# The node update and the routing to the experts as one stage with fixed lags

## The edit

The two stages become one, `stage_finish`. Every engine runs the same 92 slots, written out without loops. In slot s, PE does the product of tile s, turns tile s-30 and forms the logits of tile s-32; the other engines do their part of earlier tiles at fixed lags, and the work of a group of seven (roots, variance, choice of expert, rows) has fixed slots too. The results of a tile, also the normed rows that are scattered, are kept in that tile's own part of `k.sums`, so the copy of the normed rows (`tn` from `ts`) is gone. The output rows of a group are stored once it has been added, and the first two experts' weights are loaded behind the third and fourth load of `sc`. The experts' buffers lie in `k.sums`. The two old stage functions go. The diff is cut:

```diff
             k.sums = sums.enter_context(nc.sbuf_tensor("sums", [P, NT * CNT], F32))
             stage_sums(k)
-            stage_gnn(k)
-        with ExitStack() as experts:
-            expert_weights(k, experts)
-            stage_route(k)
+            expert_weights(k, sums)
+            stage_finish(k)
...
+def stage_finish(k):
+    nc, t, NT, D, N, W = k.nc, k.t, k.NT, k.D, k.N, k.W
+    X, CAP = k.NEXP, k.CAP
     T = 7
     NG = NT // T
+    GAIN, STATS, NORM = 10, 20, 29
+    SLOTS = NT + NORM + 14
+    assert NG * T == NT and NG >= 5
...
+        tile = k.sums[:, :].rearrange("p (n c) -> p n c", c=CNT)
+        o, o2, tn = tile[:, :, D:2 * D], tile[:, :, 0:D], tile[:, :, 0:W]
+        junk = o2
...
+        def tile_at(slot, lag):
+            return range(max(slot - lag, 0), min(slot - lag + 1, NT))
+        def group_at(slot, lag):
+            q, u = divmod(slot - lag, T)
+            return (q,) if u == 0 and 0 <= q < NG else ()
...
+                n = 0
                 for q in range(NG):
+                    after(sp, with_sc, (q - 1) * T - 1)
+                    sp.dma_start(sc[:, q % 2], k.sctab[q * T * P:(q + 1) * T * P, :].rearrange("(t p) c -> p t c", p=P)).then_inc(sc_in[q % 2], 16)
+                    if q == 1:
+                        for ch in range(2):
+                            sp.dma_start(gw[:, ch, :], t["L0_ffn_gate_w"][ch * P:(ch + 1) * P, :]).then_inc(gate_in, 16)
+                        sp.dma_start(gb[:, :], t["L0_ffn_gate_b"].partition_broadcast(P)).then_inc(gate_in, 16)
+                    if q in (2, 3):
+                        n += load_expert_weights(k, sp, q - 2, q - 2, ahead_in)
+                for q in range(NG):
+                    wait(sp, added, q)
...
+                def add_acc(q):
+                    wait(pool, gained, q)
+                    r, of = k.acc[:, group(q), :], o2[:, group(q), :]
+                    nc.gpsimd.tensor_tensor(r[:, :, 0:MUL], r[:, :, 0:MUL], of[:, :, 0:MUL], ALU.add)
+                    for d in range(3):
+                        v = r[:, :, MUL + d::3]
+                        m = nc.gpsimd.tensor_tensor(v, v, of[:, :, (d + 1) * MUL:(d + 2) * MUL], ALU.add)
+                    m.then_inc(added.sem, 1)
+                for slot in range(SLOTS):
+                    for q in group_at(slot, GAIN + T):
+                        if q < NG - 1:
+                            add_acc(q)
+                    for q in group_at(slot, NORM + 13):
+                        wait(pool, rows_ready, q)
+                        for n in range(q * T, (q + 1) * T):
+                            pool.indirect_dma_start(k.buf, bass.IndirectOffsetOnAxis(ap=rows[:, n:n + 1], axis=0), tn[:, n, :], None)\
+                                .then_inc(scattered, 16)
...
+                def combine(n):
+                    q, u = divmod(n, T)
+                    if u == 0:
+                        dve.wait_ge(sc_in[q % 2], (q // 2 + 1) * 16)
+                    wait(dve, through, n)
+                    nc.vector.scalar_tensor_tensor(out=o[:, n, :], in0=pG[n % 2][:, 0:D], scalar=dn[:, n:n + 1], in1=sc[:, q % 2, u, :],
+                                                   op0=ALU.mult, op1=ALU.add).then_inc(with_sc.sem, 1)
...
+                def inverses(q):
+                    wait(dve, rms_ready, q)
+                    after(dve, gained, q - 1)
+                    nc.vector.reciprocal(inv[:, :, :], rms[:, :, :]).then_inc(inv_ready.sem, 1)
+                    wait(dve, inv_ready, q)
+                def gain_of(n):
+                    q, u = divmod(n, T)
+                    for h, (a, b) in enumerate(((0, MUL), (MUL, D))):
+                        m = nc.vector.scalar_tensor_tensor(out=o2[:, n, a:b], in0=o[:, n, a:b], scalar=inv[:, h, u:u + 1],
+                                                           in1=gain[:, a:b], op0=ALU.mult, op1=ALU.mult)
+                    if u == T - 1:
+                        m.then_inc(gained.sem, 1)
...
+                def variance(q):
+                    wait(dve, stat, q)
...
-                    tiles = bass.ds(q * T, T)
-                    wait(dve, ts_ready, q * T + (T - 1))
-                    nc.vector.tensor_copy(tn[:, tiles, 0:D], ts[:, j, :, :]).then_inc(tn_kept.sem, 1)
...
+                    nc.vector.tensor_copy(tn[:, tiles, D + 1], code_i[:, tiles])
...
+                LAST = NG - 1
+                for slot in range(SLOTS):
+                    for n in tile_at(slot, 0):
+                        combine(n)
+                    for n in tile_at(slot, GAIN):
+                        gain_of(n)
+                        if n == NT - 1:
+                            add_last(LAST)
+                            for n_ in range(LAST * T, NT):
+                                statistics(n_)
+                    for n in tile_at(slot, STATS):
+                        if n < LAST * T:
+                            statistics(n)
+                    for q in group_at(slot, T + 1):
+                        mean_squares(q)
+                    for q in group_at(slot, T + 2):
+                        inverses(q)
+                    for q in group_at(slot, STATS + T):
+                        if q < LAST:
+                            variance(q)
+                    for q in group_at(slot, STATS + T + 1):
+                        if q < LAST:
+                            scales(q)
+                        if q == LAST - 1:
+                            variance(LAST)
+                            scales(LAST)
+                    for q in group_at(slot, NORM + 10):
+                        centre(q)
+                    for q in group_at(slot, NORM + 11):
+                        choose(q)
+                    for q in group_at(slot, NORM + 13):
+                        place_rows(q)
...
+                def norm(n):
+                    if n % T == 0:
+                        wait(act, ln_ready, n // T)
+                    nc.scalar.activation(tn[:, n, 0:D], k.acc[:, n, :], ACT.Identity, scale=rstd[:, n:n + 1], bias=shift[:, n:n + 1])\
+                        .then_inc(tn_ready.sem, 1)
+                def turn_copy(n):
+                    wait(act, turned, n)
+                    after(act, gated, n - 2)
+                    nc.scalar.copy(tT[:, n % 2].rearrange("p a b -> p (a b)"), pT[n % 2][:, 0:D]).then_inc(turned_ready.sem, 1)
...
+                for slot in range(SLOTS):
+                    for n in tile_at(slot, NORM):
+                        norm(n)
+                    for n in tile_at(slot, NORM + 2):
+                        turn_copy(n)
+                    for n in tile_at(slot, 1):
+                        square(n)
+                    for q in group_at(slot, T + 1):
+                        root_squares(q)
+                    for q in group_at(slot, STATS + T):
+                        if q < NG - 1:
+                            root_variance(q)
+                    for q in group_at(slot, STATS + T + 1):
+                        if q == NG - 2:
+                            root_variance(NG - 1)
+                    for q in group_at(slot, NORM + 10):
+                        exp(q)
...
+                def product(n):
+                    after(pe, with_sc, n - 2)
+                    for ch in range(4):
+                        m = nc.tensor.matmul(pG[n % 2][:, ch * MUL:(ch + 1) * MUL], tile[:, n, ch * P:(ch + 1) * P],
+                                             w2[:, min(ch, 1), :], start=True, stop=True)
+                    m.then_inc(through.sem, 1)
...
+                for slot in range(SLOTS):
+                    for n in tile_at(slot, 0):
+                        product(n)
+                    for n in tile_at(slot, NORM + 1):
+                        turn(n)
+                    for n in tile_at(slot, NORM + 3):
+                        gate(n)
+                    for q in group_at(slot, NORM + 12):
+                        counts(q)
...
+        def in_sums(*dims):
+            a = used[0]
+            used[0] += math.prod(dims)
+            names = "abc"[:len(dims)]
+            return k.sums[:, a:used[0]].rearrange(f"p ({' '.join(names)}) -> p {' '.join(names)}", **dict(zip(names, dims)))
         w1, w2, b1, b2 = k.xw1, k.xw2, k.xb1, k.xb2
-        xb, xT = sb("xb", [P, 2, R, W]), sb("xT", [P, 2, 2, R * P])
-        hid, yo = sb("hid", [P, M, CAP]), sb("yo", [P, 2, R, D])
-        xr, ids = sb("xr", [P, 2, R, D]), sb("ids", [P, 2, R], I32)
+        xb, xT = in_sums(2, R, W), in_sums(2, 2, R * P)
+        hid, yo = in_sums(M, CAP), in_sums(2, R, D)
+        xr, ids = in_sums(2, R, D), sb("ids", [P, 2, R], I32)
+        assert used[0] <= k.NT * CNT
```

More of the change, by code:

```diff
@@ L1 @@
+import math
 from contextlib import ExitStack
@@ L1414, in stage_gnn @@
[L1414 to L1537, removed]
-            @block.scalar
-            def _(act):
-                for x in (squares, rms_ready):
-                    x.credit(act)
-                def root_squares(q):
-                    wait(act, eps_in, q)
```

(220 more changed lines are left out.)

127 lines of the change are left out of this document (38 added, 89 removed).

## The computation

```python
# graph branch, after the sums over edges (ns, nv) and their degree
dn = rsqrt(maximum(deg, 1.0))
os_ = (ns * dn[:, None]) @ w2_s * inv2 + sc_s
ov = einsum('nud,uv->nvd', nv * dn[:, None, None], w2_v) * inv2 + sc_v
os_ = os_ * rsqrt(mean(os_ * os_, axis=1, keepdims=True) + EPS) * g_s
ov = ov * rsqrt(mean(ov * ov, axis=(1, 2))[:, None, None] + EPS) * g_v[None, :, None]
x = x + concatenate([os_, ov.reshape(N, 3 * MUL)], axis=1) + attention_branch(xn)
# expert branch: one expert for each token, at most C = 977 tokens for an expert
h = layernorm(x)
probs = softmax(h @ gate_w + gate_b)
idx = argmax(probs); prb = probs[idx]
pos = (cumsum(one_hot(idx), axis=0) * one_hot(idx)).sum(-1) - 1
buf[idx, pos] = h                      # where pos < C
y = relu(buf @ w1 + b1) @ w2 + b2      # for each expert
x = x + nan_to_num(y[idx, pos] * prb * (pos < C))
```

## The kernel as it stood

| | before |
|---|---|
| median of 3 runs (lowest to highest) | 3124.79 us (3121.55 to 3124.94) |
| the profiled execution: its own time / its span | 3122.87 us / 3121.1 us |
| PE, DVE, ACT, POOL busy over the span | 89%, 72%, 60%, 62% |
| TensorE's granted clock, mean of the execution | 0.934 |

### One profiled run, no edit

How to read it: one execution, slowest core, us unless ns; L and a number is a source line. 1 busy time by engine, 2 the same in 40 slices (tenths; PEclk the granted TensorE clock), 3 DMA queues, 4 the chain that set the end, 5 groups by cost and what they waited for, 6 DMA issues and landing times. The chain is left out here.

```text
span 3121.1 us, 70786 instructions
## 1 busy us (share of the span) xinstructions
PE 2767.0 (89%) x16494; PEld 2111.0 (68%) x16601; DVE 2257.2 (72%) x7307; ACT 1874.1 (60%) x4558; POOL 1929.2 (62%) x1955
## 2 busy tenths in 40 slices
PE   0997899999999999879999999999997954999998
PEld 0886556655556555668888888888886954666675
DVE  3898777777777677579999999999997664223223
ACT  6785555555555555468888888887886342222322
POOL 5563777777777777667777777777775225332232
PEclk9998999999999999989999999999999555999999
DMA  7643333333333333356666666666667252122320
GB/s 195 238 163 107 129 125 129 127 128 121 127 126 128 128 124 127 115 188 210 209 211 209 210 212 206 214 207 206 215 208 136 83 160 96 63 69 63 114 65 10
DMA packets 238192, 460.32 MB, mean 147 GB/s; under 512 B 52982, under 2 KB 152842, under 8 KB 237880
## 3 DMA queue, kind: packets, MB, share of 16 engines
q0 software_dynamic: 88144, 239.64, 23.2%
q1 hardware_dynamic: 148390, 219.08, 22.2%
q10 hardware_dynamic: 1600, 0.92, 0.2%
HBM read 290.77 MB, written 175.44 MB: 149 GB/s over the span
## 5 line engine op out<-in xcount | busy, mean ns | idle before, releaser
L1054 POOL DMA_INDIRECT s_y<-ysctab,s_w x830 | 799.5, 963 | 265.9 <-issue 255.1
L1186 PE MATMUL s_pO<-s_eq,s_msg 128*128 128x128 f32 x6640 | 914.4, 281 | 36.1 <-DVE s_msg L1153 27.2
L1186 PEld LDWEIGHTS s_pO<-s_eq,s_msg 128*128 128x128 f32 x6640 | 845.6, 192 | 138.9 <-issue 120.9
L786 POOL DMA_INDIRECT rec<-e_rec,e_place x784 | 758.6, 968 | 265.5 <-issue 201.3
L1102 ACT COPY sums<-s_pO x831 | 483.2, 582 | 208.8 <-PE s_pO L1186 207.4
L1181 PE MATMUL s_pO<-s_zero_b 128*128 128x512 bf16 x725 | 277.1, 382 | 30.1 <-issue 22.4
L951 PE MATMUL e_pW<-e_fc,e_h 64*128 64x256 f32 x1568 | 298.2, 460 | 2.9 <-DVE e_rec L880 2.4
L879 DVE TENSOR_SCALAR e_rec<-e_pW,e_shb 128x128 f32<-128x128 f32 x392 | 136.3, 348 | 225.0 <-PE e_pW L951 224.0
L1082 ACT ACTIVATE s_eq<-iota,s_w 128x128 f32<-128x128 f32 x830 | 287.5, 397 | 11.3 <-DMA s_w<-rec 11.3
L1143 DVE TENSOR_TENSOR s_ev<-s_y,s_w 128x384 f32<-128x384 f32 x415 | 227.2, 548 | 41.7 <-DMA s_y<-ysctab,s_w 39.9
L800 ACT ACTIVATE e_h<-e_pH 128x512 f32<-128x512 f32 x196 | 117.1, 597 | 197.2 <-PE e_pH L936 137.4
(11 more groups left out here) (301 smaller groups left out, 4929.6 us busy)
## 6 DMA issues: line engine op xcount, KB each, us to landing
s_w<-rec SPq DMA_DIRECT2D x208, 528.0 KB
s_y<-ysctab,s_w POOLq DMA_INDIRECT x830
ysctab<-n_ysc SPq DMA_DIRECT2D x49, 256.0 KB, 2.1
rec<-e_rec,e_place POOLq DMA_INDIRECT x784
buf<-e_zeros SPq DMA_DIRECT2D x48, 172.0 KB, 2.8
x_w<-in_L_ffn_w SPq DMA_DIRECT2D x16, 512.0 KB, 5.4
x_w<-in_L_ffn_w SPq DMA_DIRECT2D x8, 1024.0 KB, 7.6
x_xb<-buf SPq DMA_DIRECT2D x8, 952.0 KB
```

Source lines behind the costliest of these rows:

```text
L786: pool.indirect_dma_start(k.rec, bass.IndirectOffsetOnAxis(ap=place[:, j, g:g + 1], axis=0), rec[:, j, g, :], None).then_inc(sent[j].sem, 16)
L1054: pool.indirect_dma_start(y[:, s_, :], None, k.ytab, bass.IndirectOffsetOnAxis(ap=w[:, c_, q, D + 1:D + 2].bitcast(I32), axis=0)).then_inc ...
L1186: add = nc.tensor.matmul(pO[:, bass.ds(at[q] + a * P, P)], msg[:, m % 4, g % 2, 2 * a:2 * a + 2, :].rearrange("p b u -> p (b u)"), eq[:, m ...
```

## Forecast, written ahead of the run

It took TensorE to bound the node update and VectorE the routing after the products: 52 + 62 + about 62 + 11 us make 187 instead of 224 us, so 37 us less, 3087 us, range 3064 to 3111 us.

## Measured

The kernel needs nearly the same time, 0.34% less.

The changed kernel takes 3112.76 us (median of seven runs, 3111.33 to 3114.54); the kernel before, beside it, 3124.76 us. The ratio is 0.9966, with a 95% interval of 0.9956 to 0.9976: 12 us less, where 37 were forecast. The profiled execution took 3113.04 us, with a span of 3111.3 us.

What follows compares the result with a forecast made beforehand.

Steps and rivals of the forecast that it cites:

- the 187 us forecast: Both stages fused: products, overlapped routing, VectorE's remaining work and the last scatters were to take 187 us instead of 224.
- The change fills the 34 us between the stages with other work and removes 14.1 us of copies: Between node update and routing, TensorE's 34 us of little work gets other tiles' work; VectorE loses 14.1 us of copies.
- TensorE stays at half clock: Fused stage: no higher clock expected, since it stayed at 0.50 with TensorE busy 94% of the first stretch.
- 29 slots of products alone take 52 us, 20 slots with products and routing 62 us: Fused stage's TensorE part: 29 slots at 1.8 us, then 20 at 3.1 us with turning, logits and counts.
- the sum: Estimate of the fused stage: 52 and 62 us of slots, about 62 us of VectorE, 11 us of scatters; 187 us.
- TensorE and VectorE would take turns: Fused stage: fixed order and two product banks prevent overlap, 152 plus about 117 us make 269, 3170 in all; slower 0.05.
- From there VectorE takes about 62 us, with 8.5 us for a group's routing: After the products VectorE is the limit: five groups at about 8.5 us plus remaining gains, statistics and scales, about 62 us.
- The last seven scatters and their landing add 11 us: Stage's end on GpSimd: only the last group's seven scatters, at 0.97 us each, and their landing remain, 11 us.
- The time ahead of the stage was taken as unchanged: Stages before the fused one: no change was counted there; the stage's 37 us less gave 3087 us directly.

## Looking back

### Why the prediction had the direction right and the size wrong

The main causes of the small gain are two of about the same size. The fused stage takes 201.1 us, not the 187 us forecast, and it begins later, 14.9 us in the profiles compared, mostly since GpSimd's indirect DMAs in unchanged earlier stages take 7 to 9 ns longer each (13.1 us over 1614 of them). Inside the stage, stalls made VectorE come 8.4 us late to the fourth group's rows, and from there GpSimd's scatters set the end.

- *The change fills the 34 us between the stages with other work and removes 14.1 us of copies.* Right: the stage became 22.6 us shorter (223.7 to 201.1 us). Writing the loops out, which the forecast gave no time, is part of it: with that alone the old stages took 219.0 us.
- *TensorE stays at half clock.* Right: 0.50 in every stretch of the fused stage, the level of 1.2 GHz, though TensorE was busy 51.25 of 51.5 us in one of them.
- *29 slots of products alone take 52 us, 20 slots with products and routing 62 us.* They took 54.5 and 51.5 us, 8 us less in all. The first turn follows the 31st product, so the split was 31 to 18, and 16 of the 49 tiles had their logits when the products ended: more of the routing was left for later than the sum had it. The overlap worked; that TensorE and VectorE would take turns did not come about here.
- *From there VectorE takes about 62 us, with 8.5 us for a group's routing.* This step failed: 75 us. The rows of the last three groups came 7.7 to 9.1 us after those of the group before, as forecast, but those of the second, third and fourth group 23.5, 20.3 and 18.0 us. VectorE's work was sized as if nothing held it. In the kernel before, all groups but the last shared one buffer for the gains' results, and VectorE began a group only when GpSimd had added the one before, so the two did not meet (longest gain 417 ns); in the last group, which had a buffer of its own, they did (longest 1415 ns). Now each tile has its own place, and gains with two SBUF inputs run beside GpSimd's additions: two of them took 4.73 us instead of 0.60. Then VectorE waited 6.1 us for an addition that stood behind scatters in GpSimd's fixed order. ScalarE and TensorE stopped with VectorE; TensorE idled 20 us for ScalarE's norms and copies. With the gain read from PSUM, and the addition moved ahead, the stage took 192.7 us and the kernel 3102.56 us, so 8.4 us of the stage's 14 us over the forecast are shown. There the three steps were 22.3, 14.8 and 18.0 us; what makes up the rest of them was not tested.

  The Trainium skill, GPSIMD Engine Reference, section 1 (Specifications), says that GpSimd shares its SBUF interfaces with VectorE and contends with VectorE instructions that have two SBUF inputs. By that, the combination, with one input in PSUM, and the statistics, with one input, should not stretch, and the trace agrees: beside additions they took 0.46 to 0.48 us and 0.41 us, as elsewhere. One input was not enough everywhere: in the kernel before, a small operation with a single SBUF input (128x14, on the mean squares) took 1.11 us beside an addition instead of 0.17.
- *The last seven scatters and their landing add 11 us.* This step failed as well: it was 19.9 us from the last rows to the experts' start. Not seven scatters but the last 28 ran in one chain, from the fourth group's rows on. Each came 1.28 us after the one before, 0.97 us of its own and 0.30 us between, so seven took 8.9 us where VectorE gave a group's rows every 8.3 us; when the last rows came, GpSimd was two scatters of the group before behind (nine were left). Behind the last scatter the stage's end took 9.1 us, the landing included, for which the sum had some 4 us, though it lay inside the 224 us that the sum was set against.
- *The time ahead of the stage was taken as unchanged.* This step was never argued, and it cost about as much as the stage's shortfall of 14 us. In five profiles of kernels with the old stages the records' DMAs take 960 to 961 ns (medians), the gathers for the sums 946 to 947, and the first product comes at 2420.0 to 2423.9 us; in six with the fused stage 969 to 972, 953 to 957, and 2430.0 to 2438.5 us. Longer streams, the loops and the order of loads were each tried in one run and are not the cause; the trigger is not found.

### What to carry to other kernels

When a buffer per tile replaces a shared one, ask which engines the old order and its wait kept apart: here VectorE's operations with two SBUF inputs met GpSimd's additions, and moving one input to PSUM took the stretch away. In a stage with fixed slots, an in-order engine that waits for a group's result stops all tiles behind it, so order the queue by who is waiting (additions before scatters). Where one engine feeds another, compare their paces before summing up the end: the scatters of a group took 8.9 us and its choice 8.3, so the scatters, not the last choice, set the end. Compare the start of the changed stretch in both traces before its length: a difference from code that did not change can be as large as the one looked for.

### What had not been expected of the hardware

The same indirect DMA instruction, from the same code on the same data, had two ranges of median duration, 960 to 961 or 969 to 972 ns for the records, by what the rest of the program was. With 784 of them and 830 gathers, the stage's start came 12.5 us later on average (2421.6 us in five profiles, 2434.1 us in six). It is no general slowing: the experts' gathers, whose buffer the change moved, went from 1006 or 1007 ns to 998 to 1002. And beside GpSimd's additions of 1.1 to 1.3 us a gain of 0.3 us could take 4.4 us, through four additions on end, while the additions themselves took hardly longer than before (1136 ns in both kernels for the first of a group, 1267 and 1291 ns for the others).
